# Two-layer adaLN transformer with mixture of experts: the last update of x is summed by TensorE in PSUM instead of by VectorE and GpSimd

## The chip, the cores and the metric

The kernel runs on one core of one Trainium2 chip. The metric is the device time of one execution in microseconds; lower is better. The profile is one execution taken by the hardware profiler.

## What is computed

`x` is 8 batches of 256 tokens with 128 features, all f32. Each of the two layers adds a gated attention and a gated mixture of experts. What matters here is the end of layer 1:

```python
def _L1_ffn_ref(x_btd, Wr, br, W1, b1, W2, b2):
    ...
    gated = out * disp_g.reshape(E, cap, 1)
    y = jnp.zeros((N, Dm), x.dtype).at[disp_tok].add(gated.reshape(E * cap, Dm))
    return y.reshape(B, T, Dm)
...
x = x + ga * _L1_attn_ref(h, L1_attn_W_qkv, L1_attn_b_qkv, L1_attn_W_out, L1_attn_b_out)
h = _layernorm(x, axis=-1) * (1 + cb) + sb
x = x + gb * _L1_ffn_ref(h, L1_ffn_Wr, L1_ffn_br, L1_ffn_W1, L1_ffn_b1, L1_ffn_W2, L1_ffn_b2)
return x
```

There are 8 experts with room for 308 rows each, and each token goes to two experts. `gb` is one vector of 128 numbers per batch.

## The kernel before

Tokens lie as 16 tiles of 128 tokens (`NT`), two per batch (`TB`). `x` stays in SBUF all the time as 128 partitions by 16 tiles by 128 features, 1 MB. The program is written by hand for each engine, and each engine's order is the order of the text; engines meet only at semaphores. `batch_tiles(t, b)` is the part of a tile array that belongs to batch b: 128 partitions by 256 numbers, 128 KB.

In layer 1 the experts run one after the other. TensorE (`experts`, `f1`, `f2`) computes an expert's output, VectorE adds the bias and the gate into `o_e` (lines 1505 and 1506 for the last expert), and GpSimd writes the rows to DRAM with indirect DMAs (`scatter`, line 633), three of them per expert, each with its own 128 or 52 rows. Since a token has two experts, its two rows go to two different arrays in DRAM, which both lie in `y_rank`: the first array has the output of a token's first expert, the second that of its second. `s_scat[e]` counts the scatters of expert e that have landed.

The end of the program then goes like this:

- SP waits until the scatters of experts 0 to 6 have landed, and reads the whole first array in one DMA of 1 MB into `y` (line 436, `s_part_in[0]`). It waits for the scatters of expert 7 and reads the second array in eight DMAs of 128 KB, one per batch, into `y_last` (line 441, `s_y_in[b]`). A token's first expert is the one with the lower number, so expert 7 writes to the second array alone. `y_last` lies in the memory of layer 0's `w1` weights, and the profile calls it `w`.
- VectorE waits for `y`, multiplies it by `gb` (line 1338) and adds it to `x` (line 1339), both over all 16 tiles (`x_most`).
- Then, batch by batch, `y_last` is multiplied by `gb` and added to `x` (`x_experts`): VectorE does batches 0, 1, 3, 4 and 6 (lines 1313 and 1314), GpSimd batches 2, 5 and 7 (lines 680 and 681; `POOL_LAST`).
- SP stores each batch when its `x` is final (line 461), in the order of the batches, and waits for the stores.

TensorE and ScalarE have nothing to do after the last expert. An f32 product on TensorE is carried out as two matmul instructions, each with its own weight load. PSUM has 8 banks; those that the last experts use are 2 and 3 (by turns) and, for the last expert, 4, 5 and 6. `keep_warm` issues products of `ident` that nobody reads, at other places of the program.

Of the kernel before, what the change touches and what calls it, by code (L numbers as in the profile page):

```python
# [6 lines left out]
ALU = mybir.AluOpType  # L7
# [6 lines left out]
P = 128  # L14
B = 8
T = 256
D = 128
# [22 lines left out]
LOC_SCALE = float(HD) ** -0.5  # L40
EPS = 1e-5
NEG = -1e30
POOL_LAST = (2, 5, 7)
LOOK = 3
FIRST = 2

# [1 line left out]
def adaln_moe_kernel(nc, a, out):  # L48
    with ExitStack() as ctx:
# [237 lines left out]
        s_pr_done = sem("s_pr_done")  # L287
        s_ap_ready = sem("s_ap_ready")
        s_x_final = sem("s_x_final")
        s_x_final_pool = sem("s_x_final_pool")  # L290

        s_ex_in = sem("s_ex_in")
        s_ex_ready = sem("s_ex_ready")
# [61 lines left out]
        def _(sp):  # L355
# [43 lines left out]
            for l in range(2):  # L399
                hv = h_dram[l][0:N, :].rearrange("(i p) d -> p i d", p=P)  # L400
                for b in range(B):
                    if l == 1 and b == 4:
                        sp.wait_ge(s_x_mid, FIRST)
                        sp.wait_ge(s_xe_ready, B - FIRST)
                        sp.dma_start(w1[1][:, 4:8, :], a["L1_ffn_W1"][4:8].rearrange("e d f -> d e f")).then_inc(s_w1b_in, 16)
                    sp.wait_ge(s_h2_ready, B * l + b + 1)
                    sp.dma_start(batch_tiles(hv, b), h2[:, b % 2]).then_inc(s_h2_out[b % 2], 16)
                    if l == 1:
                        hv1 = h_dram[1][ROWS:ROWS + N, :].rearrange("(i p) d -> p i d", p=P)
                        sp.dma_start(batch_tiles(hv1, b), h2[:, b % 2]).then_inc(s_h2_out[b % 2], 16)  # L410
                    if l == 0:
                        zero_rows(0, b)
                if l == 0:

                    sp.dma_start(w1[0][:], a["L0_ffn_W1"].rearrange("e d f -> d e f")).then_inc(s_w1_in[0], 16)
                    sp.dma_start(w2[0][:], a["L0_ffn_W2"].rearrange("e (c p) d -> p e c d", p=P)).then_inc(s_w2_in[0], 16)
                    sp.dma_start(b2[0][:], a["L0_ffn_b2"].rearrange("(o e) d -> o (e d)", o=1).partition_broadcast(P)
                                 ).then_inc(s_b2_in[0], 16)
                    sp.dma_start(w_qkv[:], a["L1_attn_W_qkv"].rearrange("(c p) d -> p c d", p=P)).then_inc(s_wqkv_in, 16)
                    sp.dma_start(w_out[:], a["L1_attn_W_out"]).then_inc(s_wqkv_in, 16)  # L420
                    sp.dma_start(b_out[:], a["L1_attn_b_out"].rearrange("(o d) -> o d", o=1).partition_broadcast(P)
                                 ).then_inc(s_bout_in, 16)
                    mod_rows(1)
                for e in range(E - 1):
                    sp.wait_ge(s_scat[e], scat_count(l))
                    if l == 1:
                        continue
                    if e == 1:
                        sp.wait_ge(s_f1_done, FC * 4)
                    if e == 2:  # L430
                        sp.wait_ge(s_f2_done, 4)
                    if e >= 3:
                        sp.wait_ge(s_part_ready, e - 2)
                    sp.dma_start(part[e][:], y_dram[e][0:N, :].rearrange("(i p) d -> p i d", p=P)).then_inc(s_part_in[e], 16)
                if l == 1:
                    sp.dma_start(y[:], y_rank[0:N, :].rearrange("(i p) d -> p i d", p=P)).then_inc(s_part_in[0], 16)
                sp.wait_ge(s_scat[E - 1], scat_count(l))
                y_rows = y_dram[E - 1][0:N, :] if l == 0 else y_rank[ROWS:ROWS + N, :]
                yv = y_rows.rearrange("(i p) d -> p i d", p=P)
                for b in range(B):  # L440
                    sp.dma_start(batch_tiles(y_last, b), batch_tiles(yv, b)).then_inc(s_y_in[b], 16)
                if l == 0:
                    sp.wait_ge(s_part_ready, E - 2)
                    sp.dma_start(w1[1][:, 0:4, :], a["L1_ffn_W1"][0:4].rearrange("e d f -> d e f")).then_inc(s_w1_in[1], 16)
                    sp.dma_start(w2[1][:], a["L1_ffn_W2"].rearrange("e (c p) d -> p e c d", p=P)
                                 ).then_inc(s_w2_in[1], 16)
                    sp.dma_start(b2[1][:], a["L1_ffn_b2"].rearrange("(o e) d -> o (e d)", o=1)
                                 .partition_broadcast(P)).then_inc(s_b2_in[1], 16)
                    for k in range(TOPK):
                        zero_rows(1, k)  # L450
                        spare_rows = h_dram[1][N + 2 * E * P * k:N + 2 * E * P * (k + 1), :]
                        sp.dma_start(spare_rows.rearrange("(p a q) d -> p a (q d)", p=P, q=4),
                                     zeros[:].rearrange("p a d -> p (a d)").unsqueeze(1).to_broadcast([P, 4, 4 * D])
                                     ).then_inc(s_zero_h[1], 16)
            ov = out.rearrange("b (t p) d -> p (b t) d", p=P)
            for b in range(B):
                if b in POOL_LAST:
                    sp.wait_ge(s_x_final_pool, POOL_LAST.index(b) + 1)
                else:
                    sp.wait_ge(s_x_final, b + 1 - sum(p < b for p in POOL_LAST))  # L460
                sp.dma_start(batch_tiles(ov, b), batch_tiles(x, b)).then_inc(s_x_out, 16)
            sp.wait_ge(s_x_out, 16 * B)

# [2 lines left out]
        def _(pool):  # L466
# [203 lines left out]
            for st in range(E + 5):  # L670
                if 0 <= st - 5 < E:
                    scatter(1, st - 5)
                if 0 <= st < E:
                    gather(1, st)
            for b in POOL_LAST:

                pool.wait_ge(s_y_in[b], 32)
                pool.wait_ge(s_x_most, 2)
                gb = mod_b[1][:, b:b + 1, GB, :].to_broadcast([P, TB, D])
                link(g.tensor_tensor(batch_tiles(y_last, b), batch_tiles(y_last, b), gb, ALU.mult))  # L680
                g.tensor_tensor(batch_tiles(x, b), batch_tiles(x, b), batch_tiles(y_last, b), ALU.add
                                ).then_inc(s_x_final_pool, 1)


        @block.scalar
        def _(act):
# [172 lines left out]
            g.activation(ex[:], lg[:], ACT.Exp).then_inc(s_ex_ready, 1)  # L859
            g.activation(table_in[:, 3:4], table_in[:, 1:2], ACT.Silu)  # L860
            experts(1, ACT.Silu)


        @block.tensor
        def _(pe):
# [327 lines left out]
            search(1)  # L1193
            experts(1)


        @block.vector
        def _(dve):
# [107 lines left out]
                    ins = g.tensor_tensor(dst, src, b_gate[:].unsqueeze(1).to_broadcast([P, TB, E]), ALU.add)  # L1306
                ins.then_inc(s_lg_ready, 1)

            def x_experts(l, b):

                dve.wait_ge(s_y_in[b], 16 * (l + 1))
                gb = mod_b[l][:, b:b + 1, GB, :].to_broadcast([P, TB, D])
                link(g.tensor_tensor(batch_tiles(y_last, b), batch_tiles(y_last, b), gb, ALU.mult))
                ins = g.tensor_tensor(batch_tiles(x, b), batch_tiles(x, b), batch_tiles(y_last, b), ALU.add)
                if l == 0:
                    ins.then_inc(s_x_mid, 1)
                    dve.wait_ge(s_x_mid, b + 1)
                else:
                    ins.then_inc(s_x_final, 1)

            def add_part(l, e):

# [5 lines left out]
                g.tensor_tensor(y[:], y[:], part[e][:], ALU.add).then_inc(s_part_ready, 1)  # L1328
                dve.wait_ge(s_part_ready, e)

            def x_most(l):

                if l == 1:
                    dve.wait_ge(s_part_in[0], 32)
                gb = mod_b[l][:, :, GB, :].unsqueeze(2).to_broadcast([P, B, TB, D])
                y4 = y[:].rearrange("p (b t) d -> p b t d", t=TB)
                x4 = x[:].rearrange("p (b t) d -> p b t d", t=TB)
                link(g.tensor_tensor(y4, y4, gb, ALU.mult))
                g.tensor_tensor(x4, x4, y4, ALU.add).then_inc(s_x_most, 1)
                dve.wait_ge(s_x_most, l + 1)  # L1340

            def values_sigmoid():
                dve.wait_ge(s_ex_ready, 1)
# [178 lines left out]
            def experts(l):  # L1522
                for st in range(E + 5):
                    if st == 0:
                        slot_columns(l, 0)
                    if 0 <= st < E:
                        onehots(l, st)
                    if l == 0 and st == 3:
                        bias_gate()
                    if 0 <= st - 5 < E - 1:  # L1530
                        expert_out(l, st - 5)
                    if st - 5 == E - 1:
                        last_expert_out(l)
                    if 0 <= st + 1 < E:
                        slot_columns(l, st + 1)
                    if 0 <= st < E:
                        slot_info(l, st)
                    if l == 0 and 0 <= st - 7 < E - 1:
                        add_part(l, st - 7)
                if l == 0:  # L1540
                    add_part(l, E - 2)
                x_most(l)


            for st in range(B + 6):
# [68 lines left out]
            for st in range(B + 6):  # L1614
# [11 lines left out]
                    x_local(TB * (st - 3))  # L1626
                if 0 <= st < B:
                    if st < FIRST:
                        x_experts(0, st)
                    else:  # L1630
                        dve.wait_ge(s_xe_ready, st - FIRST + 1)
                    layer_stats(2 * B + st)
# [8 lines left out]
            search(1)  # L1641
            experts(1)
            for b in range(B):
                if b not in POOL_LAST:
                    x_experts(1, b)


# [20 lines left out]
```

## Time and profile before

| | us |
|---|---|
| median of 3 timed runs | 469.74 (469.5 to 469.75) |
| profiled execution | 468.96 |
| its span | 467.2 |

| engine | busy us | share of the span |
|---|---|---|
| TensorE | 292.3 | 63% |
| VectorE | 289.1 | 62% |
| GpSimd | 225.3 | 48% |
| ScalarE | 139.4 | 30% |

The span is the time from the first to the last instruction of the profiled execution. All places in time below are microseconds from its start. The change touches only what comes after about 437 us, so the shares above say little about it; what matters is which engine or transfer each step of the last 30 us waits for. TensorE's clock is granted at full rate (1.00, 2.4 GHz) or at half (0.50, 1.2 GHz), and the column PEclk gives its mean over a stretch. The DMA share is that of the core's 16 DMA engines and can read a little over 1 where packets overlap.

### The profile page before, as it was taken

The page shows a single profiled execution, that of the slowest core. Times are in us where ns is not written, and L with a number is a line of the kernel's source. Part 1 is how long each engine was busy: PE and PEld are TensorE (multiplying, and loading weights), DVE is VectorE, ACT ScalarE, POOL GpSimd, SP SyncE. Part 2 cuts the span into 40 slices and gives each one's busy share as a digit, 9 for nine tenths or more (in the row PEclk, how much of TensorE's full clock was granted, in tenths as well). Part 3 has the DMA queues.
Part 4 walks back from the last instruction along what each step waited for, and adds up shares of the span by engine and source line. Part 5 has one row for each costly group of instructions (what it writes and reads, how often), then busy time and mean ns, then how long its engine had stood idle before and what let it go on. Part 6 is the DMA issues. An engine that isn't in the chain of part 4 may idle for free.

```text
span 467.2 us, 6604 instructions
## 1 busy us (share of the span) xinstructions
PE 292.3 (63%) x2065; PEld 229.1 (49%) x2065; DVE 289.1 (62%) x1109; ACT 139.4 (30%) x277; POOL 225.3 (48%) x331
## 2 busy tenths in 40 slices
PE   3777841046999979405888888876201179999300
PEld 1567620034687657203677777775100058887200
DVE  3588777776254333565589999874577873542263
ACT  2656400020433523001655555541100004323100
POOL 3255544007767787724626554312130066777721
PEclk9989955557999989955799999985555579999955
DMA  4466689501114445779900001300000001111162
GB/s 144 141 210 247 234 294 329 184 28 35 48 43 136 141 131 139 214 197 295 377 5 24 25 24 29 109 25 22 22 1 0 1 21 36 39 42 41 46 189 79
DMA packets 40504, 50.75 MB, mean 109 GB/s; under 512 B 3811, under 2 KB 23862, under 8 KB 40470
## 3 DMA queue, kind: packets, MB, share of 16 engines
q1 hardware_dynamic: 36886, 43.61, 29.6%
q0 software_dynamic: 3584, 6.73, 4.7%
q8 instruction: 17, 0.28, 0.2%
q14 instruction: 17, 0.14, 0.1%
HBM read 29.89 MB, written 20.43 MB: 108 GB/s over the span
## 4 chain that ended last, share of the span: by engine, by line
DVE 30%; POOL 28%; issue 20%; PE 14%; DMA 4%; ACT 2%; SPq 0%; DVEq 0%; POOLq 0%; ACTq 0%
POOL arena L617 11%; POOL y_rows L633 9%; DVE junk L1391 6%; PE psum L873 4%; POOL y_rank L633 4%; DVE row_max L1576 3%; DVE z L1230 2%; PE psum L1148 2%; POOL rstd L475 2%; DVE prob L1585 2%; DMA mod_b<-mod_rows 2%; DMA y<-y_rank 1%; PE psum L981 1%; DVE fails L1399 1%; PE psum L1118 1%
## 5 line engine op out<-in xcount | busy, mean ns | idle before, releaser
L617 POOL DMA_INDIRECT arena<-h_rows,row_idx x56 | 61.2, 1093 | 83.1 <-DVE row_idx L1468 67.8
L1043 PE MATMUL psum<-w,arena 128*128 128x128 f32 (+1 forms) x448 | 55.5, 281 | 2.8 <-ACT arena L768 2.8
L768 ACT ACTIVATE arena<-psum,vec_cols 128x512 f32<-128x512 f32 (+1 forms) x64 | 38.2, 603 | 62.1 <-PE psum L1026 61.3
L1043 PEld LDWEIGHTS psum<-w,arena 128*128 128x128 f32 (+1 forms) x448 | 51.8, 186 | 5.7 <-issue 4.5
L1026 PE MATMUL psum<-xgT,w 128*128 128x512 f32 (+1 forms) x128 | 50.8, 543 | 1.3 <-ACT xgT L762 0.8
L475 POOL TENSOR_TENSOR rstd<-var_eps,minus_half 128x2 f32<-128x2 f32 x32 | 22.7, 708 | 57.9 <-DVE var_eps L1222 57.9
L633 POOL DMA_INDIRECT y_rows<-o_e,row_idx x32 | 41.1, 1284 | 9.8 <-issue 9.8
L981 PE MATMUL psum<-count,same 128*128 128x3 bf16 x30 | 5.6, 187 | 48.9 <-DVE junk L1391 48.9
L1026 PEld LDWEIGHTS psum<-xgT,w 128*128 128x128 f32 x128 | 24.6, 203 | 19.3 <-issue 16.4
L1148 PE MATMUL psum<-v_grp,arena 128*128 128x36 f32 x256 | 31.6, 282 | 0.3 <-ACT arena L830 0.3
L1148 PEld LDWEIGHTS psum<-v_grp,arena 128*128 128x128 f32 x256 | 31.5, 201 | 0.5 <-issue 0.5
L1459 DVE COPY slot<-psum 128x24 f32<-128x24 f32 x16 | 2.9, 183 | 45.5 <-PE psum L1001 45.5
L762 ACT COPY xgT<-psum 128x512 f32<-128x512 f32 (+1 forms) x16 | 8.0, 500 | 73.8 <-PE psum L873 73.8
L981 PEld LDWEIGHTS psum<-count,same 128*128 128x128 bf16 x30 | 3.1, 104 | 51.8 <-DVE junk L1391 51.8
L585 POOL TENSOR_SCALAR arena<-qk,sub_mask 128x256 f32<-128x256 f32 x32 | 14.8, 482 | 27.4 <-ACT qk L805 27.4
L1328 DVE TENSOR_TENSOR y<-y,w 128x2048 f32<-128x2048 f32 x6 | 13.8, 2292 | 22.7 <-DMA w<-y_rows 22.7
L873 PE MATMUL psum<-ident,z 128*128 128x128 f32 x32 | 7.3, 314 | 32.2 <-DVE z L1230 23.2
L633 POOL DMA_INDIRECT y_rank<-o_e,row_idx x24 | 23.8, 991 | 7.3 <-issue 7.3
L1391 DVE TENSOR_SCALAR_CACHE_REDUCE junk<-valT,cand 128x128 bf16<-128x128 f32 x90 | 26.4, 343 | 1.1
L1001 PEld LDWEIGHTS psum<-wmod,arena 128*128 128x128 bf16 x256 | 18.2, 164 | 16.7 <-DVE arena L1449 9.3
L873 PE MATMUL psum<-ident,prob 128*128 128x128 f32 x152 | 23.1, 296 | 4.1 <-DVE prob L1585 2.4
L1001 PE MATMUL psum<-wmod,arena 128*128 128x24 bf16 x256 | 18.0, 209 | 9.8 <-DVE arena L1449 9.8
(233 smaller groups left out, 682.7 us busy)
## 6 DMA issues: line engine op xcount, KB each, us to landing
y_rows<-zeros SPq DMA_DIRECT2D x8, 1024.0 KB, 4.7
mod_b<-mod_rows SPq DMA_DIRECT2D x2, 1536.0 KB, 10.8
h_rows<-h SPq DMA_DIRECT2D x24, 128.0 KB, 1.9
w<-in_L_ffn_W SPq DMA_DIRECT2D x1, 2048.0 KB, 11.0
w<-in_L_ffn_W SPq DMA_DIRECT2D x2, 1024.0 KB, 6.5
y_rank<-zeros SPq DMA_DIRECT2D x2, 1024.0 KB, 9.8
h_rows<-zeros SPq DMA_DIRECT2D x2, 1024.0 KB, 11.0
x<-in_L_attn_x SPq DMA_DIRECT2D x4, 256.0 KB, 4.1
```

The source lines that it names most:

```text
L475: g.tensor_tensor(rstd[:, n, TB * b:TB * b + TB], var_eps[:, n, TB * b:TB * b + TB], minus_half[:], ALU.pow).then_inc(s_rstd_ready[n], 1)
L585: last = g.tensor_scalar(k_mask[:, b % 2, :, j, :], qk[:, b % 2, 1, :].rearrange("p (n m) -> p n m", n=NB), sub_mask[:, j:j + 1], 1.0, ALU ...
L617: g.indirect_dma_start(out=xg[0:m, e % LOOK, j, :], out_offset=None, in_=h_dram[l], in_offset=bass.IndirectOffsetOnAxis(ap=row_idx[0:m, e, ...
L633: g.indirect_dma_start(out=y_dram[e] if l == 0 else y_rank, out_offset=bass.IndirectOffsetOnAxis(ap=row_idx[0:m, e, j:j + 1], axis=0), in_ ...
L768: g.activation(hid[:, (e + 1) % 2, c, 0:w], hid_bank[(FC * u + c) % 3][:, 0:w], fn, bias=vec_cols[:, k:k + 1]).then_inc(s_hid_ready, 1)
L873: ins = g.transpose(dst[0:m, c:c + k], src, ident[0:k, 0:k])
L1001: ins = g.matmul(bank[4 + e % 2][:, 0:24], onehot[:, e % 2, :, i], slot_rhs[:, e * NT + i].rearrange("p q j -> p (q j)"), start=(i == 0), ...
L1026: g.matmul(hid_bank[(FC * u + c) % 3][:, 0:CAP[l]], w1[l][:, e, c * P:(c + 1) * P], xgT[:, e % 2, 0:CAP[l]], start=True, stop=True).then_i ...
L1043: ins = g.matmul(o, hid[:, e % 2, c, j * P:j * P + m], w2[l][:, e, c, :], start=(c == 0), stop=(c == FC - 1))
L1148: ins = g.matmul(bank[6][:, j * 2 * VW:(j + 1) * 2 * VW], probT[:, u % 2, j * P:(j + 1) * P], v_grp[:, b % 2, 2 * t:2 * t + 2, j, :], star ...
L1391: ins = g.tensor_scalar(junk[:, k, :], valT[:], cand[:, k:k + 1].bitcast(F32), None, ALU.is_ge, ALU.add, accum_out=count[:, k:k + 1])
L1576: link(g.tensor_reduce(top, score_banks.rearrange("p i (t j m) -> p i t j m", t=TB, m=BL), AX_X, ALU.max))
```

## The change

The first array is read in seven DMAs, one per batch for batches 0 to 5 and one for batches 6 and 7 together. In layer 1 VectorE no longer adds: it multiplies each batch of `y`, and then each batch of `y_last`, by `gb` (`last_gated`), and tells TensorE. TensorE forms, for each batch in a bank of its own, the sum of three products with the identity matrix as the stationary operand: of `x`, right after the last expert; of the gated `y`; and of the gated `y_last`. ScalarE copies the sum from PSUM into `x`, and SP stores it. GpSimd has no part in it. In layer 0 nothing changes. The sums of `x` in banks 2 and 4 wait until VectorE has read the experts' outputs there.

```diff
-POOL_LAST = (2, 5, 7)
+SUM_BANK = (0, 1, 7, 2, 3, 4, 5, 6)
...
@@ sync @@
                 if l == 1:
-                    sp.dma_start(y[:], y_rank[0:N, :].rearrange("(i p) d -> p i d", p=P)).then_inc(s_part_in[0], 16)
+                    yr = y_rank[0:N, :].rearrange("(i p) d -> p i d", p=P)
+                    for b in range(E - 1):
+                        r = slice(TB * b, TB * b + TB if b < E - 2 else NT)
+                        sp.dma_start(y[:, r, :], yr[:, r, :]).then_inc(s_part_in[b], 16)
...
             for b in range(B):
-                if b in POOL_LAST:
-                    sp.wait_ge(s_x_final_pool, POOL_LAST.index(b) + 1)
-                else:
-                    sp.wait_ge(s_x_final, b + 1 - sum(p < b for p in POOL_LAST))
+                sp.wait_ge(s_x_final, b + 1)
                 sp.dma_start(batch_tiles(ov, b), batch_tiles(x, b)).then_inc(s_x_out, 16)
@@ gpsimd, at the end @@
-            for b in POOL_LAST:
-
-                pool.wait_ge(s_y_in[b], 32)
-                pool.wait_ge(s_x_most, 2)
-                gb = mod_b[1][:, b:b + 1, GB, :].to_broadcast([P, TB, D])
-                link(g.tensor_tensor(batch_tiles(y_last, b), batch_tiles(y_last, b), gb, ALU.mult))
-                g.tensor_tensor(batch_tiles(x, b), batch_tiles(x, b), batch_tiles(y_last, b), ALU.add
-                                ).then_inc(s_x_final_pool, 1)
@@ scalar, at the end @@
             experts(1, ACT.Silu)
+            for b in range(B):
+                act.wait_ge(s_sum_done, b + 1)
+                g.copy(batch_tiles(x, b), bank[SUM_BANK[b]][:, 0:T].rearrange("p (t d) -> p t d", t=TB)
+                       ).then_inc(s_x_final, 1)
@@ tensor, at the end @@
             search(1)
             experts(1)
 
+            def add_to_sum(b, tile, start, stop):
+
+                return g.matmul(bank[SUM_BANK[b]][:, 0:T], ident[:], batch_tiles(tile, b).rearrange("p t d -> p (t d)"),
+                                start=start, stop=stop)
+
+            for b in range(B):
+                if SUM_BANK[b] in (2, 4):
+                    pe.wait_ge(s_o_ready, 2 * E if SUM_BANK[b] == 4 else 2 * E - 1)
+                add_to_sum(b, x, True, False)
+            for b in range(B):
+                pe.wait_ge(s_rank_ready, b + 1)
+                add_to_sum(b, y, False, False)
+            for b in range(B):
+                pe.wait_ge(s_last_ready, b + 1)
+                add_to_sum(b, y_last, False, True).then_inc(s_sum_done, 1)
@@ vector @@
+            def last_gated(b, tile, arrived, ready):
+
+                dve.wait_ge(arrived, 32)
+                g.tensor_tensor(batch_tiles(tile, b), batch_tiles(tile, b),
+                                mod_b[1][:, b:b + 1, GB, :].to_broadcast([P, TB, D]), ALU.mult).then_inc(ready, 1)
...
-                x_most(l)
+                if l == 0:
+                    x_most()
...
             for b in range(B):
-                if b not in POOL_LAST:
-                    x_experts(1, b)
+                last_gated(b, y, s_part_in[min(b, E - 2)], s_rank_ready)
+            for b in range(B):
+                last_gated(b, y_last, s_y_in[b], s_last_ready)
```

## Rows read from the trace of the kernel before

**Rows 1.** The chain of waits, 437.5 to 452.4 us; start, length (us), what.

```profile
439.01 2.07 DMA y_rank<-o_e,row_idx
...
441.23 6.51 DMA y<-y_rank
...
447.76 2.30 DVE y L1338
```

**Rows 2.** The timeline, 452.8 to 459.3 us; start, length (us), engine, line, what.

```profile
452.88 0.83 DVE L1314 TENSOR_TENSOR x<-x,w 128x256 f32<-128x256 f32 x1
453.50 0.78 POOL L681 TENSOR_TENSOR x<-x,w 128x256 f32<-128x256 f32 x1
...
458.39 0.42 DVE L1313 TENSOR_TENSOR w<-w,mod_b 128x256 f32<-128x256 f32 x1
458.84 0.42 DVE L1314 TENSOR_TENSOR x<-x,w 128x256 f32<-128x256 f32 x1
```

**Rows 3.** The timeline of SP's queue, end of the program.

```profile
448.11 3.95 SPq L441 DMA_DIRECT2D w<-y_rank  x8
...
459.97 0.49 SPq L461 DMA_DIRECT2D out_x<-x  x1
```

**Rows 4.** Landing of line 461's eight stores, us after issue.

```profile
DMA to landing us min/median/max: 1.8/1.9/2.0
```

**Rows 5.** The waits of SP's queue, 441 to 468 us: total, times, longest.

```profile
SPq L441 <- DMA y_rank<-o_e,row_idx: 6.1, 1, 6.1
SPq L49 <- PEq L49: 5.0, 1, 5.0
```

**Rows 6.** The timeline of TensorE in four stretches.

```profile
216.89 2.07 PE L1108 MATMUL psum<-hT,w_qkvT 128*128 128x256 f32 x4
...
248.53 1.03 PE L1108 MATMUL psum<-hT,w_qkvT 128*128 128x256 f32 x4
...
383.97 4.00 PE L1026 MATMUL psum<-xgT,w 128*128 128x308 f32 x8 [0.55 <-issue]
387.80 0.86 PE L1001 MATMUL psum<-wmod,arena 128*128 128x24 bf16 x12
...
436.76 0.38 PE L1043 MATMUL psum<-w,arena 128*52 128x128 f32 x2
```

**Rows 7.** Landing of line 441's eight reads of the second array.

```profile
DMA to landing us min/median/max: 2.0/2.5/2.8
```

**Rows 8.** Line 633, the three scatters of expert 7.

```profile
L633 POOL DMA_INDIRECT y_rank<-o_e,row_idx x3: 909/969/997, 440.2 to 442.8; - x3
...
DMA to landing us min/median/max: 2.3/5.3/6.3
```

**Rows 9.** Line 633, four earlier scatters, 425 to 429 us.

```profile
DMA to landing us min/median/max: 2.1/2.3/2.3
```

**Rows 10.** Stretches: busy us of PE, PEld, DVE, ACT, POOL; then clock, DMA share, GB/s.

```profile
442.00:444.00 2.00, 0.00 (x0) 0.00 (x0) 0.00 (x0) 0.00 (x0) 1.40 (x2) 0.52 0.46 84
444.00:446.00 2.00, 0.00 (x0) 0.00 (x0) 0.00 (x0) 0.00 (x0) 0.00 (x0) 0.50 1.07 322
450.00:452.00 2.00, 0.00 (x0) 0.00 (x0) 1.97 (x2) 0.00 (x0) 0.00 (x0) 0.50 0.88 248
```

**Rows 11.** The timeline of VectorE, the last write of o_e.

```profile
438.79 0.28 DVE L1506 TENSOR_SCALAR o_e<-o_e,gate_s 52x128 f32<-52x128 f32 x1
```

**Rows 12.** Busy time per stretch, two earlier places where the clock was 0.5.

```profile
218.60:222.00 3.40, 2.47 (x17) 1.89 (x24) 0.00 (x0) 0.84 (x2) 2.06 (x5) 0.50 1.03 309
383.90:387.10 3.20, 3.13 (x6) 2.09 (x7) 0.79 (x3) 1.03 (x2) 2.59 (x3) 0.52 0.10 29
387.10:390.50 3.40, 3.40 (x32) 2.95 (x31) 1.40 (x8) 1.45 (x3) 2.38 (x4) 0.95 0.13 39
```

**Rows 13.** ScalarE's copies of 128x256 from PSUM at line 725; busy, mean ns.

```profile
L725 ACT COPY v<-psum 128x256 f32<-128x256 f32 x8 | 3.0, 378 | 0.0
```

**Rows 14.** Line 1108, weight loads at clock 0.5; ns min/median/max.

```profile
L1108 PEld LDWEIGHTS psum<-hT,w_qkvT x3: 286/333/337, 216.9 to 217.5; 128*128 128x128 f32 x3
```

More of the change, by code:

```diff
@@ L289, in adaln_moe_kernel @@
         s_x_final = sem("s_x_final")
-        s_x_final_pool = sem("s_x_final_pool")
+        s_rank_ready = sem("s_rank_ready")
+        s_last_ready = sem("s_last_ready")
+        s_sum_done = sem("s_sum_done")
         s_ex_in = sem("s_ex_in")
@@ L1307, in lg_, with x_experts @@
                 ins.then_inc(s_lg_ready, 1)
-            def x_experts(l, b):
-                dve.wait_ge(s_y_in[b], 16 * (l + 1))
-                gb = mod_b[l][:, b:b + 1, GB, :].to_broadcast([P, TB, D])
+            def x_experts(b):
+                dve.wait_ge(s_y_in[b], 16)
+                gb = mod_b[0][:, b:b + 1, GB, :].to_broadcast([P, TB, D])
                 link(g.tensor_tensor(batch_tiles(y_last, b), batch_tiles(y_last, b), gb, ALU.mult))
                 ins = g.tensor_tensor(batch_tiles(x, b), batch_tiles(x, b), batch_tiles(y_last, b), ALU.add)
[L1315 to L1319, printed above, removed]
+                ins.then_inc(s_x_mid, 1)
+                dve.wait_ge(s_x_mid, b + 1)
+            def last_gated(b, tile, arrived, ready):
+                dve.wait_ge(arrived, 32)
+                g.tensor_tensor(batch_tiles(tile, b), batch_tiles(tile, b),
+                                mod_b[1][:, b:b + 1, GB, :].to_broadcast([P, TB, D]), ALU.mult).then_inc(ready, 1)
             def add_part(l, e):
@@ L1329, in add_part, with x_most @@
                 dve.wait_ge(s_part_ready, e)
[L1331 to L1335, printed above, removed]
+            def x_most():
+                gb = mod_b[0][:, :, GB, :].unsqueeze(2).to_broadcast([P, B, TB, D])
                 y4 = y[:].rearrange("p (b t) d -> p b t d", t=TB)
@@ L1339, in x_most @@
                 g.tensor_tensor(x4, x4, y4, ALU.add).then_inc(s_x_most, 1)
-                dve.wait_ge(s_x_most, l + 1)
+                dve.wait_ge(s_x_most, 1)
             def values_sigmoid():
@@ L1628, in _ @@
                     if st < FIRST:
-                        x_experts(0, st)
+                        x_experts(st)
                     else:
```

## The prediction

> **What bounds the kernel now.** I read the chain of waits for the last 30 us first, since the change touches only what follows the last scatters. It shows one path with nothing beside it [rows 1]: the scatters of experts 0 to 6 land at 441.2, one 1 MB read of the first array takes 6.51 us, VectorE then makes two passes over all 16 tiles of 2.30 us each, and only then do the batches begin. The timeline of that stretch gives the batches [rows 2]: VectorE does five of them, GpSimd three beside it. Beside GpSimd a 128x256 add on VectorE takes 0.83 us, alone 0.42. VectorE ends with batch 6 at 459.26. SP's queue [rows 3] issues the last store at 459.97, and a store lands about 2.0 us after its issue [rows 4], so the results are out at 462.0. Then SP waits 5.0 us for TensorE's sequencer at the end of the program [rows 5], up to the span's end at 467.2. That tail I leave as it is: TensorE has been without work since 437.1 [rows 6], so what it does there is not work left over, and starts when SP joins.
>
> So the end is set by VectorE's work, not by data: SP issued the eight reads of the second array from 448.11 on [rows 3], and the last landed at 451.6 + 2.7 = 454.3 [rows 7], 5 us before VectorE came to use it. The reads of the second array began so late for a reason of their own: SP waited 6.1 us for the last scatter [rows 5].
>
> **The change, part by part.**
>
> *First array in seven reads.* SP issues them from 441.23 as before. The eight reads of the second array are the same kind, 128 KB in 0.49 us each (3.95 for eight) [rows 3], and landed 2.0 to 2.8 us after issue [rows 7]. So batch 0 is there at 443.2, and the last read (256 KB) is issued at 444.2 and lands at about 447.2 instead of 447.74. SP is free at 444.7, before it could go on anyway.
>
> *When the second array starts.* Three scatters of expert 7 were issued from 440.2 to 442.8. They landed after 2.3, 6.3 and 5.3 us [rows 8]; earlier ones all took 2.1 to 2.3 [rows 9]. The two slow ones were issued once the 1 MB read stood in the DMA engines, which were at a share of 1.07 from 444 to 446 [rows 10]; both landed at about 448, right behind it. With small reads two ends are possible. If scatters slip in between reads, the last lands 2.3 to 3 us after its issue: 445.1 to 445.8. If they still wait until the first array is through, they land just behind it as now, at about 447.5, or at worst at 448.1 as now. I take 446.3, the middle of 445.1 and 447.5. The last read then lands 6.2 us later, as now (448.11 to 454.3): 452.5.
>
> The Trainium skill ("DMA: Bandwidth & Descriptors", Queues, rings and completion order) says that a DMA engine takes turns between the queues that have work, one packet from each. By that the scatters would not have waited behind the single big read, and [rows 8] show that they did; the rule would put the start of the second array at 445.1 in the new form, a gain of at most 1 us on my value.
>
> *VectorE.* Removed: 4.6 us of whole-array passes and five batches. Added: sixteen 128x256 multiplies at 0.42 alone [rows 2], say 0.43 with the wait, since GpSimd computes nothing beside them now. That is less than the 0.49 between arrivals, so each is done 0.43 us after its data. Adds are gone.
>
> *GpSimd.* Its three batches are gone. It was no bound.
>
> *TensorE, x products.* Eight identity products (each two instructions, f32, 256 columns) stand behind the last expert. They start at 437.2; the three that need bank 4 and later wait for VectorE's last o_e, at 439.07 [rows 11]. At 0.5 us each (two such products took 1.03 at full clock [rows 6]) they are done by 441, more than 2 us before the first array is there. That gap hides them; nothing else waits for TensorE.
>
> *TensorE, the other sixteen products.* This is what is late next. At full clock a product is 0.5 us. At the lower level, 1.2 GHz (granted clock 0.5), four products of 308 columns took 3.83 us [rows 6], which is 0.80 for 256 columns, and two of 256 took 2.07, or 1.03 each with the tail of the second [rows 6]. I take 0.9. The clock fell to 0.5 at 442.1, 5 us after the last matmul [rows 6, 10]. The x products move that idle time to 441 to 443.7 and so may or may not keep it up. I assume that it is down when the first product on the first array starts, at 443.2 + 0.43 + 0.05 = 443.7 (0.05 is my allowance for a hand-over between engines; the chain shows 0.02 to 0.04 for one [rows 1]). For its return there are two rows. TensorE worked without a gap from 383.97 and was at full clock a little after 387 (granted 0.52, then 0.95) [rows 12]. From 216.9 it also worked, but with a gap of about 1 us, and was still at 0.50 at 222 [rows 12]. The new stream has no gap: at 0.9 us a product and 0.49 between arrivals there is always one ready. So I take the return at 449, between 3.5 and 7 us after its start. Until 449 it does 5.9 products, the other 2.1 take until 450.05; the second array's eight, all waiting or arriving every 0.49, take 8 x 0.5 and end at 454.05. Arrival alone would give 452.5 + 0.43 + 0.05 + 0.55 = 453.5 (0.55: one product with its tail), so TensorE's backlog costs 0.5 us at this start of the second array, and the choice between 445.1 and 446.3 hardly matters.
>
> *ScalarE and the stores.* A copy of 128x256 out of PSUM takes 0.38 [rows 13], with 0.05 for each hand-over 0.48; it keeps up. The last store is issued at 454.55 and lands at 456.6. SP is no bound: its first store can go at 451.0, and seven more at 0.49 are at 454.4. The stores now share the DMA engines with the end of the reads; at 248 GB/s and a share of 0.88 [rows 10] the engines can move some 280 GB/s, and 3 MB from 442.7 on take 11.2 us, to 453.9. That is under 456.6 and costs up to 0.3 us where both run.
>
> **The sum.** Stores out at 456.6 instead of 462.0: 5.4 us less. The profiled execution took 468.96 us (span 467.2) and would take 463.6; the median of the three timed runs is 469.74, so 464.3.
>
> **The rivals.**
>
> *A. The forecast*, with the spread of its terms. Early scatters and a clock that stays up: last read landed at 445.1 + 6.2 = 451.3, stores out at 451.3 + 0.43 + 0.05 + 0.55 + 0.48 + 2.0 = 454.9, 7.1 us less: 462.6. Clock back only at 450.9: first array done at 450.9, second at 454.9, 0.9 later: 465.2. Chance 0.6.
>
> *B. The last scatter lands no earlier.* Then the second array starts at 448.1 as now, its last read lands at 454.3, TensorE is through at 455.3 and the stores are out at 457.8: 4.2 us less, 465.5. For it: [rows 8], if any read stream holds scatters back. Against: the stream ends near 447. Chance 0.13.
>
> *C. The clock stays at 1.2 GHz through both streams.* Sixteen products at 0.9 are 14.4 us from 443.7: 458.1, stores out at 460.6, 1.4 us less, 468.3; at 0.80, 466.7. For it: the granted clock is 0.5 from 442.1 to the end, and [rows 12] have a stretch that did not bring it back. The Trainium skill ("TensorE: Matmul & The Clock Gate", Why this matters for your kernels) warns against putting matmuls behind such idle gaps, and that is what this change does; the trace agrees that the clock falls after idle time. Against: the stream is denser than the one that failed. Chance 0.12.
>
> *D. Slower.* The clock stays down and the products don't overlap, because each waits for its own semaphore and loads its weights only then: 0.33 for the load [rows 14] and 1.03 for the pair, 1.36 us each. Sixteen take 21.8 us, to 465.5, stores out at 468.0, 6.0 us later than now: 475.7. This path decides against the change from (462.0 - 2.5 - 443.7) / 16 = 0.99 us a product. Against: while a backlog stands, semaphores are already met and the loads run ahead, as PEld does in all dense stretches. Chance 0.05; a few tenths of a product less and it ends in C.
>
> *E. Nothing changes*, since the 5 us at the program's end or something else outside this path takes the gain back: 469.7. I see no row for it. Chance 0.04. The remaining 0.06 I spread over B and C like cases in between.
>
> **How the numbers follow.** A is likeliest: 464.3. The range from 462.8 to 468.4 takes in A but for its very end, B, and C. A difference of 0.2% (0.94 us) is about what a measurement of this kernel can tell from none. Faster by more than that: A, B, C and what lies between, less the slow edge of C (1.4 us is close to the bound), 0.89. Within it: E and that edge, 0.05. Slower: D and a little, 0.06.
>
> **What the profile would show.** Right: seven reads from 441.2 at 0.49; multiplies of 0.43 on VectorE that end about half a us behind each landing; x products between 437.2 and 441; the next sixteen products without a gap, 0.9 us apart at first and 0.5 after the clock's return near 449; the second array's reads from about 446.3; the last store at 454.6, and again about 5 us behind its landing. Wrong would be: reads of the second array still from 448 (B), a granted clock of 0.5 to the end with product starts 0.8 or more apart (C), starts above 0.99 apart (D), the last store issued early but a longer tail (E), or multiplies longer than 0.49.

## The result and the profile after

| | before | after |
|---|---|---|
| median of the timed runs, us | 469.75 | 457.77 |
| profiled execution, us | 468.96 | 457.82 |
| its span, us | 467.2 | 456.1 |

The ratio is 0.9757, with a 95% interval from 0.9733 to 0.9781: 12.0 us faster. The forecast was 464.3 with a range down to 462.8, so the kernel gained more than twice what was forecast. The two profiles are compared along the same path. First the SP queue's timeline after, then its waits from 430 us on:

```profile
440.67 3.46 SPq L441 DMA_DIRECT2D y<-y_rank  x7
445.68 3.94 SPq L446 DMA_DIRECT2D w<-y_rank  x8
450.00 4.20 SPq L463 DMA_DIRECT2D out_x<-x  x8
```

```profile
SPq L446 <- DMA y_rank<-o_e,row_idx: 1.5, 1, 1.5
SPq L49 <- DMA out_x<-x: 1.4, 1, 1.4
SPq L49 <- PEq L49: 0.2, 1, 0.2
```

The last line is the surprise: the wait of 5.0 us behind the stores [rows 5] is 0.2 us now. Line 49 is the end of the program, where each engine closes with a DRAIN and then meets the others. Two of its rows, for the queues of GpSimd and of SP, in the kernel before (duration in ns, start in us):

```profile
L49 POOLq DRAIN  x1: 10062/10062/10062, 456.9 to 456.9; - x1
...
L49 SPq COMPARE_BRANCH  x1: 42/42/42, 461.9 to 461.9; - x1
```

Kernel after:

```profile
L49 POOLq DRAIN  x1: 13483/13483/13483, 439.0 to 439.0; - x1
...
L49 SPq COMPARE_BRANCH  x1: 42/42/42, 455.7 to 455.7; - x1
```

SP's COMPARE_BRANCH marks that its stores have landed. GpSimd's DRAIN ended at 456.9 + 10.06 = 467.0 before, 5.1 us later than that, and at 439.0 + 13.48 = 452.5 after, 3.2 us earlier. A DRAIN's row can begin before the work in front of it is done (after the change it begins at 439.0, and GpSimd worked until 443.2), so its length says little; its end does. GpSimd's last instruction, from its timelines, was batch 7's add before and the last scatter after:

```profile
456.95 0.78 POOL L681 TENSOR_TENSOR x<-x,w 128x256 f32<-128x256 f32 x1
```

```profile
442.30 0.91 POOL L635 DMA_INDIRECT y_rank<-o_e,row_idx  x1 [0.30 <-issue]
```

They ended at 457.7 and 443.2, and the DRAIN's end lies 9.3 us behind both.

The difference of the spans, 11.1 us, has three parts. The first read of the first array starts 0.56 us earlier (440.67 against 441.23), behind code that did not change. From there to the landed stores it is 455.7 - 440.67 = 15.0 us against 461.9 - 441.23 = 20.7: 5.6 us, the forecast's share. The rest, 4.9 us, is the tail.

TensorE's timeline after, and its busy time and clock by stretch:

```profile
436.67 3.86 PE L1196 MATMUL psum<-x,ident 128*128 128x256 f32 x16
443.32 1.86 PE L1196 MATMUL psum<-y,ident 128*128 128x256 f32 x6 [2.79 <-DVE y L1335]
...
448.96 4.10 PE L1196 MATMUL psum<-w,ident 128*128 128x256 f32 x16
```

```profile
440.00:442.00 2.00, 0.53 (x3) 0.13 (x1) 0.00 (x0) 0.00 (x0) 1.69 (x2) 1.00 0.22 66
442.00:444.00 2.00, 0.68 (x3) 0.36 (x3) 0.85 (x3) 0.00 (x0) 0.91 (x1) 1.00 0.88 262
444.00:446.00 2.00, 1.62 (x7) 0.87 (x7) 1.24 (x3) 0.00 (x0) 0.00 (x0) 1.00 0.83 243
```

The clock is full (1.00) where it was half before [rows 10]: it did not fall in the gap of 2.8 us between the products of x and of y. In the rows that follow it reads 1.00 up to 454, past the last product.

### The profile page after: what moved, and what is told of

It is laid out like the page before. It is cut to its first block, busy times and chain, and to the rows that moved or that the text cites. A ratio compares the mean times of both kernels' runs of the same rounds, so it can differ in the third digit from the quotient of the medians.

```text
span 456.1 us, 6707 instructions
## 1 busy us (share of the span) xinstructions
PE 307.6 (67%) x2113; PEld 239.2 (52%) x2113; DVE 284.1 (62%) x1113; ACT 142.5 (31%) x285; POOL 219.1 (48%) x325
## 4 chain that ended last, share of the span: by engine, by line
POOL 29%; DVE 28%; issue 20%; PE 14%; DMA 4%; ACT 2%; SPq 1%; POOLq 0%; DVEq 0%; ACTq 0%
POOL arena L619 12%; POOL y_rows L635 9%; DVE junk L1406 6%; POOL y_rank L635 5%; PE psum L871 4%; DVE row_max L1592 3%; DVE z L1244 2%; PE psum L1146 2%; POOL rstd L477 2%; DVE prob L1601 2%; DMA mod_b<-mod_rows 2%; PE psum L979 1%; DVE fails L1414 1%; POOL h L579 1%; PE psum L1116 1%
## 5 line engine op out<-in xcount | busy, mean ns | idle before, releaser
L1041 PE MATMUL psum<-w,arena 128*128 128x128 f32 (+1 forms) x448 | 56.7, 285 | 2.5 <-ACT arena L762 2.5
L1041 PEld LDWEIGHTS psum<-w,arena 128*128 128x128 f32 (+1 forms) x448 | 53.1, 190 | 5.5 <-issue 4.2
L871 PE MATMUL psum<-ident,z 128*128 128x128 f32 x32 | 7.8, 332 | 29.1 <-DVE z L1244 20.6
## 6 DMA issues: line engine op xcount, KB each, us to landing
w<-in_L_ffn_W SPq DMA_DIRECT2D x1, 2048.0 KB, 11.1
```

The costliest lines, as they stand in the source:

```text
L871: ins = g.transpose(dst[0:m, c:c + k], src, ident[0:k, 0:k])
L1041: ins = g.matmul(o, hid[:, e % 2, c, j * P:j * P + m], w2[l][:, e, c, :], start=(c == 0), stop=(c == FC - 1))
```

## The experiments

The first read of the first array starts between 439.4 and 444.6 in the profiles below, for reasons in the code ahead of it: no edit but that of b_mid_drain touches that code, and there the delay was present before the added line ran. The kernel before has medians between 469.6 and 471.0 in the four groups of runs. So beside each median I give two lengths, both counted from that read: to the landed stores (SP's COMPARE_BRANCH) and to the end of the span. They come from one profiled execution each; in the four runs that leave the update as it is after the change (after, a_pool_late, a_pool_wait, a_pool_wait_early) the first of them lies between 14.8 and 15.3, so a few tenths say nothing.

| kernel | median us | read to stores | read to end | end behind stores |
|---|---|---|---|---|
| before | 469.75 | 20.7 | 26.0 | 5.3 |
| b_pe_late | 469.85 | 20.6 | 25.9 | 5.3 |
| b_pool_one | 466.9 | 19.6 | 22.5 | 2.9 |
| b_mid_drain | 465.35 | 20.7 | 21.1 | 0.4 |
| b_dve_all | 464.85 | 19.5 | 19.9 | 0.4 |
| a_no_pe | 461.37 | 17.1 | 17.5 | 0.4 |
| after | 457.77 | 15.0 | 15.4 | 0.4 |
| a_pool_late | 461.95 | 14.8 | 19.1 | 4.3 |
| a_pool_wait | 462.15 | 15.3 | 18.9 | 3.6 |
| a_pool_wait_early | 457.67 | 15.1 | 15.5 | 0.4 |
| a_x_late | 462.08 | 18.7 | 19.1 | 0.4 |
| a_one_read | 463.44 | 19.3 | 19.7 | 0.4 |
| a_two_queues | 459.17 | 15.3 | 15.7 | 0.4 |

### Whose tail is it?

Two theories. Drain: GpSimd can close only 9.3 us after it is done, and that set the end. TensorE: the tail comes from an engine that has been without work since 437 or has a low clock.

**b_dve_all**, the kernel before without GpSimd in the last update:

```diff
-POOL_LAST = (2, 5, 7)
+POOL_LAST = ()
```

> The kernel before, with all eight batches of the last update on VectorE and none on GpSimd; TensorE has no work at the end, as before. Theory drain (GpSimd's closing DRAIN ends 9.3 us after its last instruction, in both traces: 457.73 to 467.0 and 443.2 to 452.5, and the program can't end sooner): VectorE's last add stays near 459.3 (eight times 0.87 us alone, against five at about 1.7 beside GpSimd), stores are out near 461.9, GpSimd's drain ends near 453, so the 5 us behind the stores go: about 464.3 us, 5 less than before. Rival theory TensorE (the tail is TensorE's, which has slept since 437 or has its clock at half): the tail stays at about 5 us and the time at 469.7.

Ratio to before 0.9882 (0.9809 to 0.9956). Its first read came 3.4 us later than in the kernel before, at 444.60, so the span (464.5) understates it; from that read to the end it is 6.1 us shorter than before. VectorE took 0.80 us a batch alone (two passes of 0.42 that overlap a little) and was done with eight batches 17.6 us after the first read, with five beside GpSimd 18.0 us after it. Giving GpSimd a share had saved nothing.

**b_pool_one**, one batch left on GpSimd:

```diff
-POOL_LAST = (2, 5, 7)
+POOL_LAST = (2,)
```

> The kernel before, with batch 2 alone on GpSimd and seven on VectorE. Theory drain: GpSimd ends near 454.2, its drain near 463.5; the stores are out near 462, so the tail is about 1.5 us and the time about 466, between the two others. Rival theory TensorE: the tail stays at 5 us, time about 469.7.

Ratio 0.9945 (0.9907 to 0.9984). GpSimd's last instruction and the rows of line 49:

```profile
453.15 0.78 POOL L681 TENSOR_TENSOR x<-x,w 128x256 f32<-128x256 f32 x1
```

```profile
L49 POOLq DRAIN  x1: 10062/10062/10062, 453.1 to 453.1; - x1
...
L49 SPq COMPARE_BRANCH  x1: 42/42/42, 460.5 to 460.5; - x1
```

From 453.93 to 463.16 is 9.2 us; the end behind the stores, 2.9 us, lies between the 5.3 and the 0.4 of its neighbours, as the drain theory has it.

**b_pe_late**, the kernel before with late work on TensorE:

```diff
             search(1)
             experts(1)
+            pe.wait_ge(s_x_final, 5)
+            keep_warm(1, bank[0])
```

> The kernel before, with one more product on TensorE that waits for the last batch of VectorE (459.3) and is read by nobody. Theory drain: no change, the tail stays 5 us and the time 469.7. Rival theory TensorE: it has just worked when SP joins, so the tail goes, as in the changed kernel: about 465.

Ratio 1.0013 (0.9981 to 1.0046): no change, and the tail stays. The added product ran from 457.44 to 459.09, SP's stores were out at 460.0, and GpSimd's DRAIN ended at 465.1. The TensorE theory falls.

**a_pool_late** and **a_pool_wait**, the kernel after with something late at the end of GpSimd's program; the second has the wait alone:

```diff
+        late = sb("late", [P, 2])
...
                     gather(1, st)
+            pool.wait_ge(s_last_ready, 4)
+            g.memset(late[:], 0.0)
```

> The changed kernel, with one tiny memset on GpSimd (128x2) that waits until VectorE has gated the fourth batch of the second array (about 450.5). Theory drain: GpSimd's DRAIN ends 9.3 us after the memset, near 459.9, where the program ended at 456.1: about 4 us slower, 461.7. Rival (only the scatters or the heavy 128x256 passes need draining): no change, 457.8.

> The changed kernel, with only a wait at the end of GpSimd's program, for the fourth gated batch of the second array (about 450.5), and no work behind it. If the 9.3 us run from GpSimd's last instruction of work: no change, 457.8. If they run from when its queue reaches the closing DRAIN: as with a memset there, end near 459.9, time about 461.7.

Ratios 0.986 (0.9787 to 0.9933) and 0.9839 (0.982 to 0.9858); both are some 4 us slower than the kernel after, though their stores are out as early, counted from the first read. GpSimd's row of line 49 in the first, then in the second:

```profile
L49 POOLq DRAIN  x1: 9343/9343/9343, 450.5 to 450.5; - x1
```

```profile
L49 POOLq DRAIN  x1: 9219/9219/9219, 450.9 to 450.9; - x1
```

So it takes no work at all: the 9.2 us run from where GpSimd's queue gets to its DRAIN, even with its last instruction 7 us past. The last scatter had landed by then too: SP waits for it and began its second array's reads at 446.17. A wait is enough to move the end of the program.

**a_pool_wait_early**, the same wait at an earlier event:

```diff
                     gather(1, st)
+            pool.wait_ge(s_rank_ready, 4)
```

> The changed kernel, with GpSimd's last wait put earlier: for the fourth gated batch of the first array (about 445.6), no work behind it. The closing DRAIN should then end near 445.6 + 9.2 = 454.8, about 1 us before the stores are out (455.7): no change against the changed kernel, 457.8. If any late event on GpSimd costs time whatever its place, it is slower, as with the later wait (462.15).

Ratio 0.9729 (0.9681 to 0.9777), no change against the kernel after. The DRAIN ran from 445.7 to 454.9, the stores were out at 456.0: it is a second path to the end that costs nothing until it is the longer one.

### What the 9.2 us are made of

**m_memset** and **m_indirect** are small programs that leave out all the rest of the computation: SP copies the input to the output through SBUF, and GpSimd does one memset, in the second behind one indirect gather of 128 rows. These and the next three ran once each. GpSimd's part of the second:

```python
g.indirect_dma_start(out=rows[:], out_offset=None, in_=a["L0_attn_x"].rearrange("b t d -> (b t) d"),
                     in_offset=bass.IndirectOffsetOnAxis(ap=idx[:, 0:1], axis=0)).then_inc(s_row, 16)
pool.wait_ge(s_row, 16)
pool.wait_ge(s_in, 16)
g.memset(late[:], 0.0)
```

> A program that only copies the input x to the output through SBUF (all the rest of the computation is left out), with one 128x2 memset on GpSimd once the input is there, and no indirect DMA anywhere. If GpSimd's closing DRAIN takes 9.2 us by itself, it takes them here too, and the program ends some 9.3 us after the memset, later than its store. If it is the price of indirect DMAs that GpSimd has issued, the DRAIN takes well under 1 us and the store sets the end.

> The same small program, in which GpSimd first gathers 128 rows by one indirect DMA, waits for them, and then does the same memset (the rest of the computation is left out too). By itself: 9.2 us, as without the gather. Price of indirect DMAs: 9.2 us here and under 1 us without the gather; if it grows with their number, something between.

The closing DRAIN of m_memset, then of m_indirect:

```profile
L49 POOLq DRAIN  x1: 164/164/164, 7.0 to 7.0; - x1
```

```profile
L49 POOLq DRAIN  x1: 257/257/257, 7.4 to 7.4; - x1
```

Neither of my two readings was right: the DRAIN doesn't cost 9.2 us by itself, and one indirect DMA adds only 0.09. The full kernel issues 112 of them (56 gathers, 56 scatters), and 9.2 / 112 is 0.08. So I varied their number and their size. m_ind32 is m_indirect with a loop around the gather (and a larger `rows`); m_ind112 has 112 in place of 32, and m_few112 is m_ind112 with 16 rows instead of 128 in each gather:

```diff
-            g.indirect_dma_start(out=rows[:], out_offset=None, in_=a["L0_attn_x"].rearrange("b t d -> (b t) d"),
-                                 in_offset=bass.IndirectOffsetOnAxis(ap=idx[:, 0:1], axis=0)).then_inc(s_row, 16)
-            pool.wait_ge(s_row, 16)
+            for k in range(32):
+                g.indirect_dma_start(out=rows[0:128, k, :], out_offset=None, in_=a["L0_attn_x"].rearrange("b t d -> (b t) d"),
+                                     in_offset=bass.IndirectOffsetOnAxis(ap=idx[0:128, 0:1], axis=0)).then_inc(s_row, 16)
+            pool.wait_ge(s_row, 16 * 32)
```

> The small copying program (the rest of the computation is left out) with 32 indirect gathers of 128 rows on GpSimd instead of one. If each indirect DMA issued since the last DRAIN adds a fixed price to the closing one, (0.257 - 0.164) = 0.09 us by the two small programs and 9.2 / 112 = 0.08 by the full kernel: the closing DRAIN takes 0.16 + 32 x 0.08 to 0.09 = 2.8 to 3.1 us. If the number plays no part: 0.26.

> The same with 112 gathers of 128 rows, as many indirect DMAs as the full kernel issues (56 gathers and 56 scatters). Price per DMA: 9.2 to 10.5 us. Number without a part: 0.26. A price that comes from other things in the full program (its length, its other instructions): well under 9.2.

> The same with 112 gathers of 16 rows each instead of 128. Price per DMA: as with 128 rows, 9.2 to 10.5 us. Price per row: about an eighth of that, 1.3 us.

The closing DRAINs of m_ind32, m_ind112 and m_few112, in this order:

```profile
L49 POOLq DRAIN  x1: 2798/2798/2798, 43.0 to 43.0; - x1
```

```profile
L49 POOLq DRAIN  x1: 9337/9337/9337, 142.8 to 142.8; - x1
```

```profile
L49 POOLq DRAIN  x1: 9333/9333/9333, 131.6 to 131.6; - x1
```

A straight line: 0.164 us plus 0.082 for each indirect DMA gives 2.79 for 32 and 9.35 for 112, whatever it moves. (0.10 us of each is the memset, which lies inside the DRAIN's row; a_pool_late has it too and 9.343, a_pool_wait has not and 9.219.) All of them had landed in m_ind112 when the DRAIN began, as GpSimd had waited for them. What the DRAIN does in this time no run shows.

**b_mid_drain**: if the price is for DMAs issued since the last DRAIN, it can be paid where GpSimd is idle. The kernel before with one line more:

```diff
             gate_parts(1)
+            g.drain()
```

> The kernel before, unchanged but for one explicit DRAIN on GpSimd between its gate parts and the gathers of layer 1, where it waits for the search (about 345 to 376). Price per indirect DMA since the last DRAIN: that DRAIN takes 64 x 0.082 = 5.3 us in the idle stretch, the closing one only 48 x 0.082 = 3.9, so it ends near 457.7 + 3.9 = 461.6, just before the stores are out (462.0): the 5 us tail goes, about 464.7 us. If a closing DRAIN costs 9.2 us whatever came before: no change, 469.7, or later by what the extra one delays.

Ratio 0.9904 (0.9876 to 0.9933): by one line 4.3 us faster than the kernel before in the same group of runs (469.63). GpSimd has issued 64 indirect DMAs up to that line and issues 48 behind it. The extra DRAIN and, from the rows of line 49, the closing one:

```profile
L670 POOLq DRAIN  x1: 5887/5887/5887, 346.0 to 346.0; - x1
```

```profile
L49 POOLq DRAIN  x1: 4816/4816/4816, 459.9 to 459.9; - x1
...
L49 SPq COMPARE_BRANCH  x1: 42/42/42, 464.9 to 464.9; - x1
```

The extra DRAIN ended at 351.9, 5.3 us behind GpSimd's last instruction in front of it (346.56), and 64 x 0.082 is 5.2. GpSimd has nothing to do there until 379.5. This execution was 3.0 us behind the kernel before at the first read (444.25), and 2.8 of these already at 340.7, before the extra DRAIN. GpSimd's last add ended at 460.7; the closing DRAIN ended at 464.7, 4.0 us later, and 0.16 + 48 x 0.082 is 4.1. The update itself is untouched (20.7 us to the stores, as before). That shows the cause in the kernel itself.

### The parts of the update itself

**a_no_pe**, the kernel after without TensorE and ScalarE: reads by batch, and VectorE multiplies and adds. (Not shown in the diff: the products and the copies are taken out, and `last_added` does both passes.)

```diff
...
-                last_gated(b, y, s_part_in[min(b, E - 2)], s_rank_ready)
+                last_added(b, y, s_part_in[min(b, E - 2)], False)
+            dve.wait_ge(s_rank_ready, B)
...
-                last_gated(b, y_last, s_y_in[b], s_last_ready)
+                last_added(b, y_last, s_y_in[b], True)
```

> The changed kernel without TensorE and ScalarE in the last update: VectorE multiplies and adds each batch of both arrays (32 passes of 128x256 at about 0.43), reads by batch as in the changed kernel, nothing on GpSimd. Shows what the sum in PSUM is worth by itself. First array's passes follow its arrival and end near 449.5 (8 x 0.87 from 442.8), the second's another 7 us behind: 456.5, against the last copy's 453.5 in the changed kernel; so 3 us slower, about 460.8, and still some 9 us faster than before. Rival theory (the gain over before comes from TensorE's sum): near 465.

Ratio 0.9831 (0.981 to 0.9852). From the read to the stores it is 17.1 us. So of the 5.6 us that the update got shorter, about 1.2 come from taking GpSimd out of VectorE's way (20.7 to 19.5 in b_dve_all), 2.4 more from reading and adding by batch (to 17.1), and 2.0 from the sum in PSUM (to 15.0).

**a_x_late**, the products of x issued with the others instead of right after the last expert:

```diff
+            pe.wait_ge(s_rank_ready, 1)
             for b in range(B):
                 if SUM_BANK[b] in (2, 4):
```

> The changed kernel, with the eight products of x issued only when the first gated batch is there (443.3) instead of right after the last expert. TensorE is idle from 437 to 443.3, so its clock falls near 442 as in the kernel before, and 24 products instead of 16 lie behind 443.3. At half clock for some 5 us (about 0.9 us a product), then at full (0.5): 443.3 + 5.5 products in 5 us + 18.5 x 0.5 = 457.6, against 453.1: 4.5 us slower, about 462.3. If the clock stays up: 443.3 + 12 = 455.3, 2.2 slower, about 460.

Ratio 0.9849 (0.982 to 0.9878), 4.3 us slower than the kernel after. Its TensorE timeline and two of its stretches:

```profile
443.69 6.21 PE L1196 MATMUL psum<-x,ident 128*128 128x256 f32 x16 [6.61 <-DVE y L1336]
449.74 3.62 PE L1196 MATMUL psum<-y,ident 128*128 128x256 f32 x16
```

```profile
444.00:446.00 2.00, 2.00 (x6) 1.55 (x6) 1.21 (x4) 0.00 (x0) 0.00 (x0) 0.50 0.85 245
...
448.00:450.00 2.00, 2.00 (x9) 1.67 (x9) 1.75 (x5) 0.00 (x0) 0.00 (x0) 0.81 0.86 250
```

Here is the clock that I had forecast for the real change: at half through the first products, back between 448 and 450. Eight products take 3.62 us at full clock, 0.45 each, and 6.21 us mostly at half, 0.78 each. So the products of x in the gap are worth 3.7 us (18.7 against 15.0). The lower clock makes 2.6 of that: the same eight products took 6.21 us instead of 3.62, and TensorE works without a gap behind them, so nothing makes it up. The remaining 1.1 is that they are out of the way. The Trainium skill ("TensorE: Matmul & The Clock Gate", Why this matters for your kernels) advises against idle gaps between bursts of matmuls. This pair of runs agrees, with those 2.6 us as the price of the gap of 6.61 us.

**a_one_read**, the first array in one DMA again:

```diff
-                    for b in range(E - 1):
-                        r = slice(TB * b, TB * b + TB if b < E - 2 else NT)
-                        sp.dma_start(y[:, r, :], yr[:, r, :]).then_inc(s_part_in[b], 16)
+                    sp.dma_start(y[:], yr).then_inc(s_part_in[0], 16)
...
-                last_gated(b, y, s_part_in[min(b, E - 2)], s_rank_ready)
+                last_gated(b, y, s_part_in[0], s_rank_ready)
```

> The changed kernel, with the first array read by one DMA of 1 MB again. If a large read holds the scatters back, the last scatter lands near 447.6 instead of 445.7 and the first array is whole near 447.2; the products then start late: y from 447.7, sixteen at 0.5 us end near 455.8 against 453.1, so 2.5 to 3 us slower, about 460.5. If scatters aren't held back by size, only the later start of the first eight products counts, and the second array's reads still start near 445.7.

Ratio 0.9855 (0.9825 to 0.9885), 5.7 us slower than the kernel after by the medians and 4.2 by the length to the end; more than I expected. SP's timeline and the landings of expert 7's three scatters:

```profile
443.44 0.71 SPq L439 DMA_DIRECT2D y<-y_rank  x1
450.29 3.95 SPq L444 DMA_DIRECT2D w<-y_rank  x8
```

```profile
DMA to landing us min/median/max: 2.3/5.3/6.2
```

The second array starts 6.85 us after the first, where it is 5.01 after it in the kernel after. The scatters behind the large read landed after 5.3 and 6.2 us, as in [rows 8]; with seven small reads of the same bytes the last one took 3.4 us. So it is the size of the single read that holds them back. By the Trainium skill's rule that a DMA engine takes turns between its queues ("DMA: Bandwidth & Descriptors", Queues, rings and completion order) they should have slipped in beside the large read too, and here they did not. What I had left out was the clock: nothing came for TensorE from 443.4 to 450.5, the granted clock was 0.50 from 448 to 454, and the products of y then took 5.79 us where 3.62 are enough at full clock (3.62 is what the second array's took right after):

```profile
450.46 5.79 PE L1194 MATMUL psum<-y,ident 128*128 128x256 f32 x16 [7.06 <-DVE y L1333]
456.09 3.62 PE L1194 MATMUL psum<-w,ident 128*128 128x256 f32 x16
```

**a_two_queues**, the second array's odd batches read through ScalarE's queue:

```diff
-                for b in range(B):
+                for b in range(0, B, 1 + l):
                     sp.dma_start(batch_tiles(y_last, b), batch_tiles(yv, b)).then_inc(s_y_in[b], 16)
...
+            act.wait_ge(s_scat[E - 1], scat_count(1))
+            yv = y_rank[ROWS:ROWS + N, :].rearrange("(i p) d -> p i d", p=P)
+            for b in range(1, B, 2):
+                act.dma_start(batch_tiles(y_last, b), batch_tiles(yv, b)).then_inc(s_y_in[b], 16)
```

> The changed kernel, with the four odd batches of the second array read by DMAs that ScalarE's queue issues, beside SP's four. Issue is then no longer the pace of the reads (0.49 us each); the DMA engines are (128 KB at some 280 GB/s, 0.46 us). If the issue pace held the end back: the last read lands 0.5 to 1 us sooner, TensorE's last product moves by as much, down to its own pace of 0.45 us each, and the time is about 457.0. If the DMA engines or TensorE hold it, or ScalarE's issuing delays its copies: 457.8 or a little more.

Ratio 0.9769 (0.9727 to 0.9811), which the interval can't tell from the kernel after; the lengths are 0.3 us longer. All eight reads were issued within 2.0 us instead of 3.9, and TensorE's last product did not end sooner (12.7 us after the first read against 12.4): no gain from issuing faster. None of these versions beats the changed kernel.

## Why the prediction was wrong

**The step that failed** is the one on the tail: "That tail I leave as it is", with the reason that TensorE's part "is not work left over, and starts when SP joins". The wait was put down to TensorE's sequencer [rows 5], and I built on that name. Its 5.0 us were the end of GpSimd's closing DRAIN, which 112 indirect DMAs make 9.2 us long and which started when GpSimd was done with batch 7. So "GpSimd. Its three batches are gone. It was no bound" was wrong too: GpSimd set the end of the program. The sum lacks this term. With it, the update's 5.4 us and 4.9 for the tail make 10.3 off 469.75, or 459.4, and the 0.56 us by which the first read came earlier bring it to 458.9 against 457.77 measured. Of the 1.1 us left, 0.8 is that the profiled execution before, from which the path was read, was faster (468.96) than the median (469.75), and 0.2 that the update got 5.6 us shorter and not 5.4; the last 0.1 is the difference between median and profiled execution after the change, and rounding. Rival E did name the program's end, but as something that takes the gain back; the case that the tail goes was not among the rivals.

**The rest of the sum held** but for TensorE's clock, all counted from the first read:

- *Stores out*: forecast 456.6 - 441.23 = 15.4 us, measured 15.0.
- *Second array's start*: forecast 5.1, measured 5.01. Rival B (no earlier, 6.9) is what a_one_read does.
- *Reads of the first array*: the pace was right (3.46 us for seven), the last landed at 447.5, 6.8 after the first issue where I had 6.0. Whether that cost anything was not tried.
- *VectorE*: 0.42 us a multiply, as forecast.
- *TensorE's clock*: wrong. I took it as down at the first product of y and back at 449; it was full throughout, up to when the last product ended. The products of x kept it up, which I had left open. That and a product at 0.45 us instead of 0.5 gained little, since the arrival of the data was next, as the forecast itself had it (TensorE's backlog cost 0.5 us there): the last product ended 12.4 us after the first read, forecast 12.8. So the near hit of the stores (15.0 us against 15.4) does not bear out what the forecast said of the clock.
- *Rivals C and D*, the slow ones, fall with the clock. At half it would have been closer than the 0.78 us of a_x_late look, since that mean holds some products at full clock: if the clock came back near 448.8, which is what 0.81 in 448 to 450 says, some 5.5 products took the 5.1 us before it, 0.9 each by this estimate. That is the forecast's price for half clock, and less than the 0.99 from which the change would have lost.
- *A slip in rival A*: its early case adds up to 454.8, not 454.9; the range hardly moves.

## What to carry to other kernels

A program ends with its slowest queue, not with its last store: look at every engine's closing DRAIN and when it ends, above all GpSimd's after many indirect DMAs. Be done on GpSimd early, or put a DRAIN into one of its idle stretches; here one line of that was worth 4.3 us. And work that has its data early belongs into an idle gap of TensorE, since here it also kept the clock up for what followed.

## What I had not expected of the hardware

- GpSimd's DRAIN takes 0.16 us plus 0.082 us for each indirect DMA that it issued since its last DRAIN (0.164, 0.257, 2.80 and 9.34 us for 0, 1, 32 and 112), with 16 rows or 128 in each, and with all of them landed before it begins.
- One 1 MB read from DRAM kept two small scatters waiting until it was through (5.3 and 6.2 to 6.3 us to land, in all six profiles with such a read), seven reads of the same bytes did not (3.1 to 3.5 us at most, in the seven profiles with those).
- VectorE alone did eight batches in the time in which it did five beside GpSimd's three (17.6 and 18.0 us after the first read; an add took 0.42 against 0.83 us).
